# Ten more blocks of the relation layer made on TensorE, gathered there by one-hots over all node bins

### What does this kernel compute?

```python
h = jnp.maximum(_layernorm(x, axis=-1), 0.0)
# the relation layer: bases (8, 128, 128), coefficients (16, 8)
out = h @ w_self.T
weights = jnp.einsum('rb,bio->rio', coefficients, bases)
row, col = src, dst
xc = h[col]
msg = jnp.zeros((xc.shape[0], w_self.shape[0]), dtype=x.dtype)
for r in range(16):
    sel = (edge_type == r)[:, None]
    msg = msg + jnp.where(sel, xc @ weights[r], 0.0)
out = out.at[row].add(msg)
return x + out
```

### What was edited?

Ten more blocks (numbers 16 to 25) are made without the table; GpSimd gathers 40 tiles fewer. Their node rows aren't gathered by GpSimd either. While the table is written, VectorE splits the node features into three bf16 parts. For each of the ten blocks the edges' node numbers are brought to all partitions, VectorE makes 25 one-hots of 128 x 512 in bf16, one for each bin, and TensorE multiplies the three parts of each bin by them, which leaves the turned rows of the block in bank x. The products with the bases and the mixes follow as for the other made blocks. TensorE now does two units a step in place of one chunk; a unit is three bins of one-hot products, or the turning of an early block, or one product with four bases. The ring of gathered rows is 10 blocks in place of 16, ScalarE's ring of one-hots 6 in place of 8, and the mixing shares are worked out for 104 tiles in place of 64.

```diff
-EARLY = 16
-CHUNKS = 9
-CHUNKS_AT, TAKEN_AT, SUMMED_AT = 2, 6, 16
-FOR_NORM = 4
+EARLY, OWN = 16, 10
+CHUNKS, TRIPLES = 8, 3
+UNITS, BEGIN_AT, SUM_LAG = 2, 2, 5
+FOR_NORM, PARTS_AT = 4, 14
 TURNS_AT, SUMS_AT = 12, 15
-HOTS = 8
+HOTS, OWN_HOTS, ROWS, MIDDLE = 6, 14, 10, N_NODES // 2
+
+
+def made_blocks():
+
+
+    every = (EARLY - 3) / OWN
+    own = {3 + int(n * every): [] for n in range(OWN)}
+    for n in range(OWN):
+        own[3 + int(n * every)].append(EARLY + n)
+    return [o for e in range(EARLY) for o in own.get(e, []) + [e]]
+
+
+MADE = made_blocks()
+
+
+def units_of(o):
+
+
+    return CHUNKS + (1 if o < EARLY else -(-N_BINS // TRIPLES))
 
 
 def source_order():
 
 
-    at = {SUMMED_AT + CHUNKS * e: e for e in range(EARLY)}
-    rest = iter(range(EARLY, N_BLOCKS))
+    at, units, last = {}, 0, 0
+    for o in MADE:
+        units += units_of(o)
+        last = max(last + 1, BEGIN_AT + -(-units // UNITS) + SUM_LAG)
+        at[last] = o
+    rest = iter(REST)
     return [at[k] if k in at else next(rest) for k in range(N_BLOCKS)]
 
 
-ORDER, REST = source_order(), list(range(EARLY, N_BLOCKS))
+REST = list(range(EARLY + OWN, N_BLOCKS))
+ORDER = source_order()
...
-    for n in range(2):
+    for n in range(4):
...
-        rows = c.sb("row", [P, UNROLL, TILES, D])
-        row = [rows[:, b] for b in range(UNROLL)]
+        rows = c.sb("row", [P, ROWS, TILES, D])
+        row = [rows[:, b] for b in range(ROWS)]
+        parts, columns = c.sb("parts", [P, N_BINS, 3, D], BF16), c.sb("columns", [P, N_BINS])
+        target = c.sb("target", [P, 2, BLOCK], F16)
+        spare = stage[:].rearrange("p n f -> p (n f)")
+        own_words = [spare[:, n * BLOCK:(n + 1) * BLOCK].bitcast(I32) for n in range(2)]
+        own_rows = [spare[:, n * BLOCK:(n + 1) * BLOCK].rearrange("p (t f) -> p t f", t=TILES) for n in range(2, 4)]
+        own_hots = [spare[:, 4 * BLOCK:].bitcast(BF16)[:, n * BLOCK:(n + 1) * BLOCK] for n in range(OWN_HOTS)]
...
-            for n in runs[3:]:
+            for n in runs[3:5]:
                 words(n)
+            for n in range(ring):
+                sp.wait_ge(s_out[n], 16 * len(range(n, N_BINS, ring)))
+
+            def bring_words(n):
+                ge(sp, s_decoded, n - 1)
+                first = (EARLY + n) * BLOCK
+                sp.dma_start(own_words[n % 2], g.words_dram[first:first + BLOCK].partition_broadcast(P)).then_inc(s_own_word[n % 2], 16)
+
+            bring_words(0)
+            bring_words(1)
+            for n in runs[5:]:
+                words(n)
+            for n in range(2, OWN):
+                bring_words(n)
...
+                    gp.wait_ge(s_parts, len(THREE))
...
-                if r >= UNROLL:
-                    gp.wait_ge(s_sum, ORDER.index(REST[r - UNROLL]) + 1)
+                if r >= ROWS:
+                    gp.wait_ge(s_sum, ORDER.index(REST[r - ROWS]) + 1)
                 gp.wait_ge(s_ix, decoded(o))
                 for t in real_tiles(o):
                     at = o * TILES + t
-                    gp.indirect_dma_start(row[r % UNROLL][:, t, :], None, tables,
+                    gp.indirect_dma_start(row[r % ROWS][:, t, :], None, tables,
                                           bass.IndirectOffsetOnAxis(g.index[:, at:at + 1], axis=0)
-                                          ).then_inc(s_g[r % UNROLL], 16)
+                                          ).then_inc(s_g[r % ROWS], 16)
...
-            rest_bins, early_bins = (halves_of(nc, PEE, g.bin_s, ORDER, N_BINS - 1) for _ in range(2))
+            rest_bins, early_bins, own_bins = (halves_of(nc, PEE, g.bin_s, ORDER, N_BINS - 1) for _ in range(3))
 
             def mm_sum(k):
                 o = ORDER[k]
-                both = (early_bins if o < EARLY else rest_bins)(k)
+                both = (early_bins if o < EARLY else own_bins if o in MADE else rest_bins)(k)
                 pe.wait_ge(s_hot, k + 1)
-                if o < EARLY:
-                    pe.wait_ge(s_part, (CHUNKS - 1) * (o + 1))
-                    here = early[o]
+                if o in MADE:
+                    pe.wait_ge(s_part, CHUNKS * (MADE.index(o) + 1))
+                    here = early[o] if o < EARLY else own_rows[o % 2]
                 else:
-                    r = o - EARLY
-                    pe.wait_ge(s_g[r % UNROLL], landed(REST, r))
-                    here = row[r % UNROLL]
+                    r = o - REST[0]
+                    pe.wait_ge(s_g[r % ROWS], landed(REST, r, ROWS))
+                    here = row[r % ROWS]
                 for h, a in both:
                     for t in real_tiles(o):
                         if t // HALF_TILES == h:
@@ -1768,30 +1816,45 @@
                                            start=False, stop=True, skip_group_check=True)
                 mm.then_inc(s_sum, 1)
 
-            def chunk(n):
-
-
-                e, i = divmod(n, CHUNKS)
-                if i == 0:
-                    pe.wait_ge(s_early, 16 * TILES * (e + 1))
-                    ge(pe, s_part, (CHUNKS - 1) * e)
-                    for t in range(TILES):
-                        mm = pe.transpose(p_x[:, t * P:(t + 1) * P], early[e][:, t, :], g.ident[:])
-                else:
-                    t, side = divmod(i - 1, 2)
-                    pe.wait_ge(s_turned, e + 1)
-                    ge(pe, s_part, (CHUNKS - 1) * e + i - 1)
-                    mm = pe.matmul(p_x[:], turned[:, e % 2, t * P:(t + 1) * P],
-                                   bases[:, 4 * side:4 * side + 4, :].rearrange("i b o -> i (b o)"), start=True, stop=True)
-                mm.then_inc(s_chunk, 1)
-
+            def made():
+
+
+                for j, o in enumerate(MADE):
+                    ge(pe, s_part, CHUNKS * j)
+                    if o < EARLY:
+                        pe.wait_ge(s_early, 16 * TILES * (o + 1))
+                        for t in range(TILES):
+                            mm = pe.transpose(p_x[:, t * P:(t + 1) * P], early[o][:, t, :], g.ident[:])
+                        mm.then_inc(s_filled, 1)
+                        yield
+                    else:
+                        for a in range(N_BINS):
+                            n = (o - EARLY) * N_BINS + a
+                            pe.wait_ge(s_picks, n + 1)
+                            for part in range(3):
+                                mm = pe.matmul(p_x[:], parts[:, a, part, :], own_hots[n % OWN_HOTS],
+                                               start=(a == 0 and part == 0), stop=(a == N_BINS - 1 and part == 2))
+                            mm.then_inc(s_took, 1)
+                            if a % TRIPLES == TRIPLES - 1 or a == N_BINS - 1:
+                                yield
+                    pe.wait_ge(s_turned, j + 1)
+                    for i in range(CHUNKS):
+                        t, side = divmod(i, 2)
+                        ge(pe, s_part, CHUNKS * j + i)
+                        pe.matmul(p_x[:], turned[:, j % 2, t * P:(t + 1) * P],
+                                  bases[:, 4 * side:4 * side + 4, :].rearrange("i b o -> i (b o)"),
+                                  start=True, stop=True).then_inc(s_chunk, 1)
+                        yield
+
+            units = made()
             for k in range(N_BLOCKS):
                 mm_sum(k)
-                if k == CHUNKS_AT:
+                if k == BEGIN_AT:
                     pe.wait_ge(s_in, 32)
                     pe.wait_ge(s_mix, 1)
-                if 0 <= k - CHUNKS_AT < CHUNKS * EARLY:
-                    chunk(k - CHUNKS_AT)
+                if k >= BEGIN_AT:
+                    for _ in range(UNITS):
+                        next(units, None)
...
+                if 0 <= a - PARTS_AT < len(THREE):
+                    n = a - PARTS_AT
+                    here, wide = span(THREE[n]), len(THREE[n])
+                    v.wait_ge(norm.s_h, n + 1)
+                    three_parts(v, ch, parts[:, here], turned[:, 0, 0:wide * D].rearrange("p (a f) -> p a f", f=D), g.H[:, here, :])
+                    v.sem_inc(s_parts, 1)
...
-            def mix(n):
-
-
-                e, i = divmod(n, CHUNKS)
-                v.wait_ge(s_chunk, n + 1)
-                if i == 0:
-                    v.tensor_copy(turned[:, e % 2, :], p_x[:]).then_inc(s_turned, 1)
-                    return
-                t, side = divmod(i - 1, 2)
-                there = early[e][:, t, :]
-                for j in range(4):
-                    b = 4 * side + j
-                    share, part = g.mixes[:, e * TILES + t, b:b + 1], p_x[:, j * D:(j + 1) * D]
-                    if b == 0:
-                        ins = v.tensor_scalar(there, part, share, None, ALU.mult)
-                    else:
-                        ins = v.scalar_tensor_tensor(there, part, share, there, ALU.mult, ALU.add)
-                    if j < 3:
-                        mixed.do(ins)
-                ins.then_inc(s_part, 1)
-                v.wait_ge(s_part, (CHUNKS - 1) * e + i)
```

(89 more changed lines are left out.)

### What did one profiled run look like?

The page is one execution under the profiler, slowest core; times in us unless marked ns, Lnnn a source line. Parts: engine busy times, 40 slices in busy tenths (PEclk is TensorE's granted clock), DMA queues, the critical chain, the costliest instruction groups (busy, mean ns, idle before and its releaser), DMA issues. The chain is left out here.

```text
span 4394.5 us, 65947 instructions
## 1 busy us (share of the span) xinstructions
PE 3097.0 (70%) x17524; PEld 2309.9 (53%) x17524; DVE 2476.1 (56%) x8026; ACT 1619.1 (37%) x4881; POOL 3131.6 (71%) x3269
## 2 busy tenths in 40 slices
PE   4999999999334445445538888889988665566544
PEld 2555555555234444344428888778884333333333
DVE  6677777755437667666775666666556523333100
ACT  4333333344344445445542111111114434444332
POOL 4777777777377777777607777777775777777776
PEclk8999999999665555555555555555557878887655
DMA  4644444442344444444302233332225822222222
GB/s 98 144 95 93 94 93 93 95 91 37 86 105 105 107 107 109 105 107 112 73 19 65 75 80 79 84 79 70 56 56 174 173 53 53 53 53 53 53 53 62
DMA packets 422730, 372.66 MB, mean 85 GB/s; under 512 B 287296, under 2 KB 326090, under 8 KB 419035
## 3 DMA queue, kind: packets, MB, share of 16 engines
q0 software_dynamic: 103168, 178.48, 18.0%
q1 hardware_dynamic: 315736, 189.88, 16.9%
q10 hardware_dynamic: 3456, 0.01, 0.0%
HBM read 317.94 MB, written 35.47 MB: 80 GB/s over the span
## 5 line engine op out<-in xcount | busy, mean ns | idle before, releaser
L1115 POOL DMA_INDIRECT mlp_row<-tab,rec_d x806 | 783.2, 972 | 292.7 <-issue 235.9
L1115 POOL DMA_INDIRECT gat_row<-tab,rec_d x806 | 779.6, 967 | 266.4 <-issue 241.7
L1115 POOL DMA_INDIRECT att_row<-tab,rec_d x806 | 778.5, 966 | 255.7 <-issue 244.7
L1661 POOL DMA_INDIRECT rel_row<-tab,words_in x742 | 700.2, 944 | 226.1 <-issue 225.8
L2117 PE MATMUL gat_ps_sum<-gat_row,gat_hot 128*128 128x136 f32 x1612 | 407.6, 428 | 276.8 <-DVE gat_row L2188 250.5
L1767 PE MATMUL rel_ps_acc<-rel_row,rel_hot 128*128 128x128 f32 x1484 | 313.2, 376 | 396.5 <-DMA rel_row<-tab,words_in 373.1
L1767 PEld LDWEIGHTS rel_ps_acc<-rel_row,rel_hot 128*128 128x128 f32 x1484 | 266.8, 269 | 540.2 <-issue 540.1
L2354 PE MATMUL att_ps_sum<-att_row,att_hot 128*128 128x136 f32 x1612 | 434.3, 449 | 108.6 <-DVE acc L1492 104.8
L2117 PEld LDWEIGHTS gat_ps_sum<-gat_row,gat_hot 128*128 128x128 f32 x1612 | 351.3, 311 | 301.0 <-issue 264.2
L2354 PEld LDWEIGHTS att_ps_sum<-att_row,att_hot 128*128 128x128 f32 x1612 | 370.9, 326 | 182.4 <-DVE acc L1492 177.8
L1702 ACT ACTIVATE rel_hot<-iota,rel_local 128x128 f32<-128x128 f32 x806 | 257.8, 389 | 562.3 <-PE rel_ps_acc L1767 539.1
(11 more groups left out here) (321 smaller groups left out, 5992.6 us busy)
## 6 DMA issues: line engine op xcount, KB each, us to landing
mlp_aim<-in_dst SPq DMA_DIRECT2D x195, 256.0 KB, 3.3
gat_aim<-in_dst SPq DMA_DIRECT2D x195, 256.0 KB
tab<-rel_stage SPq DMA_DIRECT2D x25, 1024.0 KB, 4.4
mlp_row<-in_edge_attr SPq DMA_DIRECT2D x390, 64.0 KB
mlp_row<-tab,rec_d POOLq DMA_INDIRECT x806
gat_row<-tab,rec_d POOLq DMA_INDIRECT x806, 2.6
att_row<-tab,rec_d POOLq DMA_INDIRECT x806
rel_row<-tab,words_in POOLq DMA_INDIRECT x742, 2.5
```

Source lines behind the costliest of these rows:

```text
L1115: gp.indirect_dma_start(row[b][:, t, :], None, table, bass.IndirectOffsetOnAxis(offsets(order[k], t), axis=0)).then_inc(s_g[b], 16)
L1661: gp.indirect_dma_start(row[r % UNROLL][:, t, :], None, tables, bass.IndirectOffsetOnAxis(g.index[:, at:at + 1], axis=0)).then_inc(s_g[r % ...
```

### What were the times without the change?

| | before |
|---|---|
| median of three runs | 4396.43 us |
| the profiled execution | 4396.24 us |
| its span | 4394.5 us |
| GpSimd busy | 3131.6 us, 71% |
| TensorE busy, matmuls | 3097.0 us, 70% |
| VectorE busy | 2476.1 us, 56% |
| ScalarE busy | 1619.1 us, 37% |
| granted TensorE clock, mean | 0.701 of full speed |

### What was expected?

The kernel was taken as bound by GpSimd's gathers, which the chain of made blocks would now hold up: 45 + 895 + 157 = 1097 us against 926 us. Predicted: 4560 us, range 4485 to 4645.

### Faster or slower?

The edit cost 3.9% of the run time.

The changed kernel takes 4569.01 us (median of eight runs, 4563.6 to 4570.1) against 4396.24 us for the kernel before. The ratio is 1.0387, with a 95% interval from 1.0376 to 1.0399: slower by 173 us. The profiled execution took 4558.27 us, with a span of 4556.5 us against 4394.5 us.

A forecast was written before the change was run, and what follows sets the result against it.

The forecast's parts named there:

- The 40 gathers fewer: On GpSimd: 40 tiles fewer to gather take away 50 us if GpSimd stays the limit.
- The cycle through bank x: From product to product, each waiting for VectorE's mix: 2.86 us; two a step need 5.7 us against 5.0 us before.
- The chain: Making the 26 blocks on TensorE and VectorE: about 895 us for 157 steps, in which GpSimd's ring of ten fills.
- The one-hot gathers: On TensorE: 750 products over 512 columns, 0.27 us each, 20 us a block, about 250 us with the sums between.
- The sum: From first to last table gather: 45 us to the chain's start, 895 of chain, 157 of gathers after, 1097 against 926.
- the products, turnings and copies: Within the chain: 208 products at two a step take 595 us; copies of 26 turned blocks add some 50 us.
- The split into bf16 parts: While the table is written: it may add a few us.

### Why was the prediction right?

The kernel was forecast at 4560 us (4485 to 4645) and took 4569.01 us.

- **The main cause.** Making 26 blocks at two units a step (a step is one sum and what TensorE does behind it) is a serial chain through bank x of one-hot products, products with the bases, and mixes, and it takes 873 us. GpSimd made some 540 gathers beside it, 675 us of work, so the ring of ten gathered blocks stays full and GpSimd, which sets the end, waits 216.3 us for sums, where it had waited for none. With only the mixing shortened to one operation of four, all else as in the changed kernel, that wait was 6.7 us and the kernel took 4362.87 us against 4404.45 us for the kernel before on that chip. The 40 gathers fewer are worth about 50 us (1.25 us each); the waits took that back four times over.
- **The cycle through bank x.** From one product to the next 2.86 us were read off one cycle of the kernel before: product, 1.2 us until VectorE starts, 1.51 us of mixing, 0.15 us back. After the change products start each 2.80 us at full clock, 5.6 us for two of them, against 5.0 us for a block's four gathers. The mix is in the cycle: leaving out three of its four operations (1.12 us) cut TensorE's idle time before the 208 products from 208.2 to 56.4 us, 0.73 us each. The chain shrank by more, 239 us, because the granted clock rose with it (from 0.88 to 0.93 up to 0.95 to 1.00 in stretches of 100 us), which made the products 39 us and the sums beside them 28 us shorter. The Trainium skill, "Perfetto Trace Analysis", section "Matmuls", says that independent groups of matmuls should rotate through different PSUM banks so that emptying one overlaps the next; here seven banks hold the sums and all products share the eighth, and the trace agrees with it, in TensorE's idle 1.67 us ahead of a product.
- **The pace, apart from the blocks.** With the ten blocks given back to GpSimd and two units a step kept, the kernel took 4508.01 us, and with one unit a step 4414.74 us: 93 us for doing the same 144 units in 72 steps in place of 144, with the ring of ten in both. One product a step needs 2.8 of 5.0 us and hides; two need 5.6 and don't. The changed kernel needs this pace, since its 314 units don't fit into 208 steps at one a step.
- **The one-hot gathers.** They were put at about 20 us a block for 75 products, with the sums between them 25 us. A block seen in the trace took 22 us with its sums (3741.4 to 3763.6 us), and 500 products left out took 107 us off the chain, 0.21 us each where 0.27 us had been estimated. As a rival for the main cause they are real but smaller than what has to be explained: with only one of the three bf16 parts multiplied, a third of the products, the kernel was still 63 us slower than the kernel before.
- **The sum.** From the first table gather to the last it was put at 45 us until the chain starts, 895 us of chain and 157 us of gathers after it, 1097 us together. The trace has 47.0, 873.4 and 154.5 us, together 1074.9 us, which is GpSimd's 664.7 us busy and 410.2 us idle. The chain was over-sized by 22 us, and that is itself a difference of two errors: the ten stretches of one-hot products took 211 us (19.7 to 22.4 us each) where 250 us had been put, and the products, turnings and copies 663 us where 595 and 50 us had been put; the spells of the lower clock are in these.
- **What was under-sized.** The split into bf16 parts was put at a few microseconds ahead of the gathers. The first table gather came 13.5 us later: 3.6 us of that had passed before the layer's first gather, and 8.4 us are the last sixteen node gathers, which waited 10.6 us in place of 2.2 us for the H tile that the split still reads. With one unit a step and no made blocks beyond the old sixteen, the kernel was 10 us slower than the kernel before, and this is the only cost of the change that its waits show. It and the chain's 22 us err in opposite ways, so by luck the total came out closer than its terms.

The shorter ring has a share in this too. It is full when the chain ends, so six blocks more in it would leave some 24 gathers fewer behind the chain, 30 us by estimate; no run has two units a step and the ring of sixteen, and at one unit a step the ring of ten never filled.

Not settled is how much a second place for the products would give back with the full mixing: no run separates the bank's wait from VectorE's own 1.51 us, and at two products a step VectorE alone would need 3.0 us of 5.0.

### What carries over to other kernels?

When work moves off the engine that sets the end, ask how long the chain is that takes it over, per step, and not how idle its engines look: here, in stretches of 100 us of the kernel before, TensorE was some 60% (58 to 62) and VectorE 30% (28 to 33) busy, and their chain through one buffer already took 2.8 us, which fits a step of 5.0 us once and not twice. A ring of fixed size passes a slower consumer on to the producer after its few blocks, and a stretch in which the bottleneck waits isn't made up later, when the others have time to spare. Before adding work at a doubled pace, run the doubled pace with the old work: it alone cost 93 us here, with the shorter ring. And when an experiment takes a wait away, look at the clock as well: part of what it gives back can be the rest of the work going faster, here some 67 of 239 us.

### What did the runs show of the hardware?

- The granted clock of TensorE did not follow from the load in a simple way. At the doubled pace it was 0.86 to 0.93 of full speed in stretches of 100 us with TensorE 65 to 77% busy, where single products took 2.07 us between others of 1.12 us, the lower of its two levels (1.2 and 2.4 GHz) between spells of the higher. With three of four mixing operations left out TensorE was 83 to 87% busy in five such stretches and the granted clock 0.95 to 1.00. With the ten blocks given back to GpSimd at the doubled pace these spells made 128 products take 169.7 us, where 143 had been expected.
- A one-hot of 128 x 512 from fp16 to bf16 took VectorE 0.359 us, less than the 0.471 us of an integer operation and the 0.692 us of an fp32 copy out of PSUM over as many columns. With three parts to multiply, TensorE was slower than that from the second step of a block on: 0.65 us a bin.
- Four mixing operations of 128 columns out of PSUM take 1.51 us, and one copy of 512 columns 0.69 us. The Trainium skill, "Perfetto Trace Analysis", section "Optimizing Scalar/DVE Operations", gives each VectorE operation an overhead for data access, about 125 ns on PSUM, and says that larger operations can help where the engine is saturated. The two rows agree on the overhead in direction, though they are different operations; VectorE wasn't saturated here (41 to 50% busy while blocks were made).
